# All twelve query and key projections of a softmax attention before its loop, with a third key buffer

### What does this kernel compute?

```python
def _L0_attn_b_ref(x, Wq, bq, Wk, bk, Wv, bv, Wo, bo):
    B, T, C = x.shape                      # 4, 1024, 128
    H = 16
    d = C // H                             # 8
    def proj(W, b):
        return (x @ W + b).reshape(B, T, H, d).transpose(0, 2, 1, 3)
    q = proj(Wq, bq); k = proj(Wk, bk); v = proj(Wv, bv)
    scores = jnp.einsum('bhtd,bhsd->bhts', q, k) * d ** (-0.5)
    attn = jax.nn.softmax(scores, axis=-1)
    out = jnp.einsum('bhts,bhsd->bhtd', attn, v)
    return out.transpose(0, 2, 1, 3).reshape(B, T, C) @ Wo + bo

x = x + _L0_attn_a_ref(_layernorm(x), ...)
x = x + _L0_ffn_ref(_layernorm(x), ...)
x = x + _L0_attn_b_ref(_layernorm(x), ...)
x = x + _L0_ffn_ref(_layernorm(x), ...)
```

### What was edited?

The three projections of the loop move into step 0: all nine from the fourth on now stand between the score tiles of step 0, in the four free banks, and the first transposed scores wait for ScalarE's reading of the last of them. The key stacks get a third buffer, since the stack of the third group is written before that of the second has been copied out. The waits that guarded `p_m` against the late projections go.

```diff
+    K_RING = 3
-        k_st = [s.sb(f"k_st{u}", [P, N], F32R) for u in range(2)]
+        k_st = [s.sb(f"k_st{u}", [P, N], F32R) for u in range(K_RING)]
...
-        FIRST, EARLY = 3, 9
+        FIRST = 3
...
-        EARLY_AT = (5, 6, 8, 9, 11, 13)
-        LATE = {9: (1, 14), 10: (2, 14), 11: (3, 14)}
+        PROJECT_AT = (5, 6, 8, 9, 11, 12, 14, 15, 16)
 
         def proj_bank(n):
             if n < FIRST:
                 return (bank[5], bank[6], p_m)[n]
-            return FREE[(n - FIRST) % len(FREE)] if n < EARLY else p_m
+            return FREE[(n - FIRST) % len(FREE)]
...
@@ gpsimd
-                if part == 0 and g == 2:
+                if part == 0 and g == K_RING:
                     for h in range(GH):
                         pool.wait_ge(*alone(h, 1))
-                if part == 0 and g > 2:
-                    pool.wait_ge(alone_in[g - 2], 16 * GH)
...
@@ scalar
-            for n in range(FIRST, EARLY):
+            for n in range(FIRST, len(PROJ)):
                 low_of(n)
                 whole_of(n)
             for step in range(1, UNITS + 1):
                 for i in range(SLOTS):
                     exp((step - 1) * SLOTS + i)
...
-                    for n in late(step, i, 1):
-                        low_of(n)
-                    for n in late(step, i, 2):
-                        whole_of(n)
...
@@ tensor, project
-                if n >= EARLY:
-                    if n > EARLY:
-                        pe.wait_ge(whole_ready, n - FIRST)
-                    step, slot = LATE[n]
-                    pe.wait_ge(qm_ready, step + int(slot >= ADD_MAX_AT[step]))
-                    if step >= 2 and slot >= O_AT:
-                        pe.wait_ge(o_done, step - 1)
-                elif n >= len(FREE) + FIRST:
+                if n >= len(FREE) + FIRST:
                     pe.wait_ge(whole_ready, n - len(FREE) - FIRST + 1)
...
@@ tensor, scores_t
                 if n == 0:
-                    pe.wait_ge(whole_ready, EARLY - FIRST)
+                    pe.wait_ge(whole_ready, len(PROJ) - FIRST)
...
@@ tensor, order
             for n in range(LEAD):
                 scores(n)
-                if n in EARLY_AT:
-                    project(FIRST + EARLY_AT.index(n))
+                if n in PROJECT_AT:
+                    project(FIRST + PROJECT_AT.index(n))
...
-                    for late_one in late(step, i):
-                        project(late_one)
```

More of the change, by code:

```diff
@@ L979, in softmax_attention @@
         FREE = [bank[n] for n in (5, 6, 3, 4)]
-        FIRST, EARLY = 3, 9
+        FIRST = 3
         STACK_AT = 2
-        EARLY_AT = (5, 6, 8, 9, 11, 13)
-        LATE = {9: (1, 14), 10: (2, 14), 11: (3, 14)}
-        def late(step, slot, after=0):
-            return [n for n, (at, first) in LATE.items() if at * SLOTS + first == step * SLOTS + slot - after]
+        PROJECT_AT = (5, 6, 8, 9, 11, 12, 14, 15, 16)
         def proj_bank(n):
@@ L993, in proj_bank @@
                 return (bank[5], bank[6], p_m)[n]
-            return FREE[(n - FIRST) % len(FREE)] if n < EARLY else p_m
+            return FREE[(n - FIRST) % len(FREE)]
         def stack_of(n):
             g, part = PROJ[n]
-            return q_st[g][:] if part == "q" else k_st[g % 2][:, part * HALF:(part + 1) * HALF]
+            return q_st[g][:] if part == "q" else k_st[g % K_RING][:, part * HALF:(part + 1) * HALF]
         def unit(n):
@@ L1038, in _ @@
                 for h in range(GH):
-                    sp.dma_start(k_pad[g % 2][h][strip(h), :].bitcast(F32), k_st[g % 2][strip(h), :].bitcast(F32)).then_inc(alone_in[g], 16)
+                    sp.dma_start(k_pad[g % 2][h][strip(h), :].bitcast(F32), k_st[g % K_RING][strip(h), :].bitcast(F32)).then_inc(alone_in[g], 16)
             sp.wait_ge(alone_in[GROUPS - 1], 16 * GH)
@@ L1303, in transpose_max @@
                 pe.wait_ge(bias_copied, 1)
-                passed = [n for n, at in LATE.items() if at < (u, MAX_T_AT[u])]
-                if passed:
-                    pe.wait_ge(whole_ready, max(passed) - FIRST + 1)
                 for t in range(UT):
@@ L1348, in transpose_output @@
                 pe.wait_ge(qm_ready, min(u + 2, UNITS))
-                pe.wait_ge(whole_ready, max(n for n, at in LATE.items() if at < (u + 2, O_T_AT)) - FIRST + 1)
                 for t in range(UT):
```

### What does the profiler show before the change?

How to read it: one execution, slowest core, us unless ns; L and a number is a source line. 1 busy time by engine, 2 the same in 40 slices (tenths; PEclk the granted TensorE clock), 3 DMA queues, 4 the chain that set the end, 5 groups by cost and what they waited for, 6 DMA issues and landing times. The chain is left out here.

```text
span 331.3 us, 5807 instructions; the slowest of 8 cores (326.6 to 331.3 us)
## 1 busy us (share of the span) xinstructions
PE 298.3 (90%) x1956; PEld 224.3 (68%) x1956; DVE 232.9 (70%) x603; ACT 162.8 (49%) x337; POOL 55.7 (17%) x73
## 2 busy tenths in 40 slices
PE   7687997999999994877999999999999976899994
PEld 3463584999999982544667666666666543799993
DVE  3558966887778766398988787898960355488782
ACT  2137951333333324488657767676678430234331
POOL 0400026222333000108001103000000003433200
PEclk9799555899999999699999999999999969599998
DMA  7981002010104000003000200200000000311500
GB/s 187 316 303 43 24 8 48 11 25 26 23 18 24 10 2 0 0 1 66 1 0 2 63 2 2 48 19 2 0 2 0 3 32 16 40 19 26 24 2 32
DMA packets 4125, 12.15 MB, mean 37 GB/s; under 512 B 1057, under 2 KB 1698, under 8 KB 3842
## 3 DMA queue, kind: packets, MB, share of 16 engines
q1 hardware_dynamic: 2882, 9.30, 9.6%
q0 software_dynamic: 1216, 2.49, 6.0%
HBM read 9.16 MB, written 1.05 MB: 31 GB/s over the span
## 5 line engine op out<-in xcount | busy, mean ns | idle before, releaser
L1168 DVE TENSOR_REDUCE s_row_max<-s_bank 128x1 f32<-128x512 f32 x128 | 80.6, 683 | 14.0 <-PE s_bank L1297 13.9
L1107 ACT ACTIVATE s_prob<-s_bank 128x512 f32<-128x512 f32 x128 | 69.0, 607 | 30.4 <-PE s_bank L1325 29.7
L1325 PE MATMUL s_bank<-s_q_st,k_pad 128*128 128x256 f32 x256 | 55.2, 305 | 0.8 <-ACT s_whole L1094 0.6
L1325 PEld LDWEIGHTS s_bank<-s_q_st,k_pad 128*128 128x128 f32 x256 | 42.9, 189 | 18.1 <-ACT s_prob L1107 8.9
L1297 PE MATMUL s_bank<-k_pad,s_q_st 128*128 128x512 f32 x128 | 52.4, 422 | 1.9 <-DVE s_row_max L1168 1.5
L593 POOL DMA_INDIRECT f_x_slot<-x_rows,f_x_index x38 | 36.7, 965 | 100.8 <-ACT f_y_parts L633 53.9
L743 DVE COPY f_turned<-f_bank 128x512 f32<-128x512 f32 (+2 forms) x44 | 27.2, 618 | 28.8 <-PE f_bank L832 26.8
L818 PE MATMUL f_bank<-w_high,f_x_parts 128*128 x152 | 40.7, 352 | 1.2 <-issue 0.7
L621 ACT ACTIVATE hid<-f_bank 128x352 f32<-128x352 f32 x38 | 17.6, 464 | 42.2 <-PE f_bank L818 42.0
L851 PE MATMUL f_bank<-f_spread,f_y_parts 128*128 128x512 f32 (+1 forms) x152 | 37.8, 370 | 0.5 <-DVE f_y_parts L757 0.5
L1338 PE MATMUL s_bank<-s_prob,v_all 128*32 128x256 f32 x512 | 34.3, 385 | 0.4 <-ACT s_prob L1107 0.4
(11 more groups left out here) (158 smaller groups left out, 375.3 us busy)
## 6 DMA issues: line engine op xcount, KB each, us to landing
w_in<-in_w_in SPq DMA_DIRECT2D x2, 1408.0 KB, 13.5
w_out<-in_w_out SPq DMA_DIRECT2D x2, 768.0 KB
k_pad<-s_k_st SPq DMA_DIRECT2D x12, 128.0 KB, 2.4
pack_b<-in_pack_b SPq DMA_DIRECT2D x1, 777.0 KB
f_x_slot<-x_rows,f_x_index POOLq DMA_INDIRECT x38, 2.9
x<-in_x SPq DMA_DIRECT2D x2, 256.0 KB, 4.6
x_rows<-xn SPq DMA_DIRECT2D x2, 256.0 KB, 3.2
pack_first<-in_pack_first SPq DMA_DIRECT2D x1, 320.0 KB, 4.2
```

What stands on the lines that cost most here:

```text
L1107: nc.scalar.activation(prob[n % (2 * GH)][:].rearrange("p a q -> p (a q)"), e_bank(n)[:], ACT.Exp, scale=SCALE).then_inc(exp_done, 1)
L1168: nc.vector.reduce_max(row_max[u % 2][:, t, h, half:half + 1], p_s[n % RING][:], AX_X).then_inc(max_done, 1)
L1325: last = nc.tensor.matmul(e_bank(n)[:, a * UQ:(a + 1) * UQ], k_pad[g % 2][h][:, first:first + P], q_st[g][:, at:at + UQ], start=True, stop ...
```

### What were the times without the change?

| what | value |
|---|---|
| median of three runs | 333.11 us (331.71 to 346.62) |
| the profiled execution | 333.07 us, span of its slowest core 331.3 us |
| span of all cores | 326.6 to 331.3 us |
| whole span, busy | PE 90%, DVE 70%, ACT 49%, POOL 17% |
| 151 to 157 us (end of step 0), busy of 6.00 us | PE 3.89, DVE 4.93, ACT 5.20, POOL 5.41 |
| 157 to 163 us (step 1), busy of 6.00 us | PE 5.81, DVE 5.53, ACT 3.52 |
| 175 to 190 us (loop), busy of 15.00 us | PE 15.00, DVE 12.48, ACT 11.15 |
| 205 to 220 us (loop), busy of 15.00 us | PE 15.00, DVE 12.79, ACT 10.40 |
| transpose of the first maxima on PE (L1308) | starts at 155.19 us |

### What was predicted before the run?

TensorE was taken to bound the loop and ScalarE the end of step 0; 4.2 us added less 2.9 us saved gave 334.4 us, 336.7 us with an even-chance clock fall; predicted 335.6 us, range 333.0 to 338.4 us.

### Faster or slower?

The edit cost 0.62% of the run time.

The kernel became slower by 0.6%: 335.45 us median against 333.66 us for the kernel before in the same set of runs, ratio 1.0062 with a 95% interval of 1.0040 to 1.0084. The medians take in some executions of either kernel that are up to 5% longer at a lower granted clock on some cores; the ratios leave those out.

What follows compares the result with a forecast made beforehand.

Steps and rivals of the forecast that it cites:

- ScalarE sets the pace at the end of step 0; about 4.2 us are added: End of step 0: ScalarE's three more pairs of readings ahead of the first transposed scores add about 4.2 us.
- TensorE's three projections are worth their length in the loop, 2.9 us: Loop: TensorE has no gap, so taking away three projections of 0.98 us each saves about 2.9 us.
- ScalarE's 4.4 us that left the loop: Loop: ScalarE's 4.4 us of work that goes is worth nothing, since ScalarE idles there.
- The forecast's other way out: Step 0 and loop: readings overlap better, freed loop gives back more than its matmuls; kernel ends near 331.5 us.
- The three projections on TensorE fit in the gaps of step 0, and only the readings hold up the first transposed scores: Step 0: TensorE's three added projections fit in gaps; only the added readings, about 4.2 us, delay the first transposed scores.
- Net 1.3 us at full clock: Whole kernel: 4.2 us added less 2.9 us saved, about 1.3 us longer, 334.4 us.
- An even chance that the clock falls, at 2 to 2.5 us: Loop: after idling, TensorE's clock falls to half and loses 2 to 2.5 us more, 336.7 us; even chance.
- the 4 us forecast: Ahead of the loop: TensorE idles about 4 us after its last transposes near 156 us.
- some 5 us at half speed: Loop, taken as bound by TensorE: some 5 us at 1.2 instead of 2.4 GHz lose 2 to 2.5 us.

### Why was the prediction right, and the term that was too large?

The main cause of the slowdown: three pairs of ScalarE readings moved from the loop, where ScalarE had time to spare, to the stretch before the first transposed scores, where everything waits for them. That stretch, from ScalarE's table load to the first transposed scores, grew from 9.7 to 14.0 us on every core, while the loop behind it (from the first transposed scores to the last output copy) became only 2.9 us shorter at full clock. With the three projections left out altogether the stretch was back at 9.75 us and the kernel took 0.9912 of the time before; with them made in step 0 it took 1.0080 on the same chip.

1. **ScalarE sets the pace at the end of step 0; about 4.2 us are added.** Right in size: 4.28 to 4.37 us on the eight cores, 4.34 us on the mean, and TensorE waited 2.56 us for the last reading. But ScalarE doesn't set the pace alone, nor was it without gaps before: it and GpSimd hand two pairs of buffers to each other. Back to back a pair of readings takes 1.25 us; every second pair began with a wait of some 0.2 us for GpSimd (two of the three added ones did), so that the three took 1.45 us each on the mean. The pair before the last one, in the kernel before:

```profile
153.57 0.78 ACT L1089 ACTIVATE s_low<-s_bank,pack_b 128x512 fp32r<-128x512 f32 x1 [0.21 <-POOL s_k_st L1058]
```

2. **TensorE's three projections are worth their length in the loop, 2.9 us.** Right: at full clock the loop took 105.14 us before and 102.21 us without them (the changed kernel with TensorE kept busy ahead of the loop, mean of eight cores), a difference of 2.9 us. Three unused projections put back in the loop lengthened the two stretches together by 2.75 us. ScalarE's 4.4 us that left the loop were put at nothing, and gave back 0.3 us at the most. The forecast's other way out, that the freed loop would give back more than its matmuls and the readings overlap better, didn't come.

3. **The three projections on TensorE fit in the gaps of step 0, and only the readings hold up the first transposed scores.** Right for the time, but a second chain was left out. The transposed scores also need VectorE's addition of the first maxima to the query stack. It ended at 156.10 us before, 0.07 us ahead of ScalarE's last reading (156.17 us), and at 158.50 us after, 2.05 us ahead of it (160.55 us). The transposes of the maxima came at 157.60 instead of 155.19 us. Of this delay of 2.4 us only 0.5 us came from the later score tiles; the rest is told in the last section. The readings hide it in the changed kernel, but it limits what faster readings would win: with the three added pairs cut to 32 of their 512 columns the stretch fell by 1.9 us only, to 12.15 us, and both chains ended within 0.1 us of each other.

4. **Net 1.3 us at full clock.** Right: with the clock held up by 16 spare matmuls, lead-in and loop together took 116.27 us, against 114.83 us on the six cores of the kernel before whose clock didn't fall either: 1.44 us more.

5. **An even chance that the clock falls, at 2 to 2.5 us.** The fall was rightly foreseen, and it came on all eight cores, though the idle time was shorter than the 4 us forecast: 2.56 us on the slowest core. The term was sized more than twice too large: the fall costs 0.9 us on the mean core (117.19 us for the two stretches together, against 116.27 us with 16 spare matmuls in the idle time that hold the clock up). The failed step is that "some 5 us at half speed" would lose half their length in a loop bound by TensorE. The length was about right; the loss was a quarter of it or less (below). The start of the loop isn't bound by TensorE alone. These windows of the slowest core, at half the clock, show VectorE busy for 1.00, 0.87 and 1.00 us of each microsecond (the third pair of numbers):

```profile
162.00:163.00 1.00, 1.00 (x5) 0.85 (x4) 1.00 (x3) 0.51 (x2) 1.00 (x1) 0.50 0.00 0
163.00:164.00 1.00, 1.00 (x5) 0.90 (x4) 0.87 (x3) 0.74 (x2) 0.16 (x1) 0.50 0.00 0
164.00:165.00 1.00, 1.00 (x4) 0.84 (x4) 1.00 (x2) 0.32 (x2) 0.00 (x0) 0.50 0.00 0
```

   There the maxima fill VectorE's time, and a TensorE at half speed delays them little. The sixteen cores of the two traces of the changed kernel fall into two sorts. On four the clock fell about a microsecond after the first transposed scores, for 3.4 us, and their loop lost 0.27 to 0.35 us against the 102.21 us at full clock. On twelve it had fallen before them, 4.7 to 6.0 us of the loop ran at half speed, and the loop lost 1.06 to 1.42 us. At its start VectorE and ScalarE both stand empty and wait for TensorE. Core 0 of the changed kernel:

```profile
158.74 0.79 PE L1303 MATMUL s_bank<-s_q_st,k_pad 128*128 128x256 f32 x2 [2.54 <-ACT s_whole L1087]
...
160.00 0.69 DVE L1157 TENSOR_REDUCE s_row_max<-s_bank 128x1 f32<-128x512 f32 x1 [3.34 <-PE s_bank L1278]
```

   VectorE's first maximum of the loop comes 1.26 us after the first transposed scores here, and 0.76 us after them with the clock held up. That VectorE's load hides the later part was read from the traces and not tried by itself. In the whole times the clock's price isn't settled: with the spare matmuls the ratio to before was 1.0050 where the changed kernel had 1.0080 beside it, with overlapping intervals, and 1.0063 in another set of runs. The page "TensorE: Matmul & The Clock Gate" of the Trainium skill (Part 1, The HAM clock gate) says that a gate sets the array's clock by how busy it has lately been, with the two states 1.2 and 2.4 GHz; the trace agrees: 0.50 after the idle time, and 1.00 throughout on all eight cores once the idle time was filled.

On the mean core the parts are 4.34 (readings) - 2.94 (loop at full clock) + 0.94 (clock), less 0.20 us that the kernel before had lost to its own fall on two cores (0.8 us on each, over eight): 2.14 us. The whole time grew by 2.07 us by the ratio (1.3 to 2.8 us) and by 1.79 us by the medians. The forecast had 2.5 us: 1.3 us, and half of about 2.3 us for the clock. That its 335.6 us came so close to the measured 335.45 us is luck in part. The chance of the fall was put too low (one in two, and all eight cores had it) and its price too high, and the forecast started from the 333.11 us of three runs, where twenty runs gave 333.66 us.

### What carries over to other kernels?

Before work is moved out of a loop into the stage ahead of it, ask for each engine that takes part which of the two places it bounds. A projection cost TensorE 0.9 us in the loop; ahead of the loop it cost 1.45 us, the pace at which ScalarE (1.25 us a pair of readings) and GpSimd (1.28 us a difference) work it off, and there they and not TensorE decide. Moving just the matmuls would save where TensorE is the bound, but here the readings come along and the move loses. List every chain that the next stage waits for, and not only the one that ends last: here a second one ended 0.07 us ahead of the first, and grew by 2.4 us itself. When an idle gap of TensorE grows ahead of a dense stretch, don't price the fall of the clock by half of its length before looking at which engine paces that stretch: here it took 0.3 us where it came a microsecond into the loop, and 1.1 to 1.4 us where the loop began with it.

### What did the runs show that was not expected?

VectorE's two small operations on the first maxima, 128 x 8 each, took 0.17 us before and over a microsecond after. The score tiles end 0.5 us later, and so the two operations now fall into GpSimd's differences (timeline of the slowest core before, then after):

```profile
154.76 0.17 DVE L1176 TENSOR_SCALAR s_neg_max<-s_unit_max 128x8 fp32r<-128x8 f32 x1
...
154.97 0.17 DVE L1178 SCALAR_TENSOR_TENSOR s_neg_max<-s_unit_max,s_neg_max 128x8 fp32r<-128x8 f32 x1
155.00 2.54 POOL L1058 TENSOR_TENSOR s_k_st<-s_whole,s_low 128x512 fp32r<-128x512 f32 x2 [0.30 <-ACT s_whole L1094]
```

```profile
152.94 2.01 DVE L1157 TENSOR_REDUCE s_row_max<-s_bank 128x1 f32<-128x512 f32 x3 [0.40 <-PE s_bank L1278]
153.44 1.27 POOL L1051 TENSOR_TENSOR s_q_st<-s_whole,s_low 128x512 fp32r<-128x512 f32 x1
...
155.00 2.51 POOL L1051 TENSOR_TENSOR s_k_st<-s_whole,s_low 128x512 fp32r<-128x512 f32 x2 [0.29 <-ACT s_whole L1087]
...
155.19 1.13 DVE L1165 TENSOR_SCALAR s_neg_max<-s_unit_max 128x8 fp32r<-128x8 f32 x1
...
156.36 1.19 DVE L1167 SCALAR_TENSOR_TENSOR s_neg_max<-s_unit_max,s_neg_max 128x8 fp32r<-128x8 f32 x1
```

The second ends at 157.55 us, 0.04 us after GpSimd's pair of operations (155.00 + 2.51), while the row maxima from PSUM keep their 0.67 us each beneath GpSimd (2.01 us for three, from 152.94 us). The page "GPSIMD Engine Reference" of the Trainium skill (Specifications) says that GpSimd shares its SBUF interfaces with VectorE, and that VectorE's instructions with two SBUF inputs, or in a mode that uses two ports, contend with it; the trace agrees for these two, and shows the wait to last to the end of GpSimd's operation. It cost nothing in the changed kernel, because ScalarE's readings ended 3.0 us later still. With the three added pairs of readings cut to 32 of 512 columns it was what left no more than some 0.1 us to win.

The clock fell without one long idle time. On the slowest core TensorE stood idle 1.43 us, made the two transposes in 0.44 us, stood idle 2.56 us, and fell to half about 1 us after it had resumed (a mean of 0.82 in the window of 161 to 162 us puts the fall at 161.64 us). With the short readings the two idle times were only 1.47 and 0.62 us, and it still fell on seven of eight cores; in the kernel before, with 1.50 and 0.61 us, on two of eight. What decides between the cores was not tried.
